# Four-head bands in all attentions, a token-major ternary MLP, and a ring that loads ten expert blocks before the expert choice

## The chip, the cores and the metric

The kernel runs on all 8 cores of one Trainium2 chip, one batch element to each core, with no exchange between them. Each core has TensorE (PE), VectorE (DVE), ScalarE (ACT), GpSimd (POOL) and SyncE (SP), which issues every transfer here. The metric is the device time of the slowest core in microseconds.

## The reference, cut to what matters

A tower of four layers on x of 8 x 256 tokens x 256 channels in float32. Each layer is a token mixer and a channel part, each added to its input after a norm (the first mixer has its own norm behind it). The names on the left are those of the kernel's stages.

```
tok  AFT mixer of 4 heads: y = sigmoid(q) * (ew @ (ek*v)) / (ew @ ek), out projection, + x, layer norm
a0   16 heads of 16: softmax(q k^T / 4 where the Fenwick mask allows, causal) v, projection
f0   W ternary = sign(W) * min(round(|W|/mean|W|), 1) for both matrices; 256 -> 1024, gelu, layer norm, 1024 -> 256
a1   16 heads: softmax(q k^T / 4) v, projection
f1   r = sigmoid(xr Wr); out = r * (relu(xk Wk)^2 Wv), with x shifted by a token mixed in
a2   logits = (q k^T + rel) / 4, causal;  rel[i, j] = q_i . rel_key[j - i + P - 1];  softmax, v, projection
moe  16 experts choose 32 tokens each (top-k of softmax over experts), gelu(x Wg) * (x Wu) Wd, weights,
     scattered back; plus one shared expert on all tokens
a3   k and v from a latent of 64: ((x Wk + x Wv) Wdown) Wupk, Wupv;
     softmax(q k^T / 16 * exp(-0.01 |i - j|)) v, projection
f3   16 experts' q, k, v and o projections of 128 wide, gated per token, one causal attention of width 128
```

## The kernel before, in words

The 256 tokens lie on the 128 partitions in two tiles (TS = 2), the channels in two chunks (KD = 2) where they are turned. h, the residual stream, stays in SBUF throughout. Each stage is a `Stage`: its own PSUM view of eight banks, its own semaphores, five instruction streams written out by hand in the order in which they run, and a barrier at its end that every engine passes, SP too. So what SP has still to issue in a stage holds back the next stage's start. Nothing else orders the work; within a stream the order of the code is the order of the queue.

Every stage starts with `Norm`: statistics by VectorE, a root by ScalarE, then TensorE turns the result; `keep_clock` (L169) gives TensorE filler products meanwhile (they are the L172 rows).

a0, a2 and a3 are `attention` (L357), with three kinds of scores: a0 "mask", a2 "bias" with causal mask, a3 "mult". It works on units of two heads (u), eight of them. q and k, projected to PSUM, are split into a high and a low fp32r part; `selectors` (L322, made by POOL in tok) are matrices by which TensorE copies the high and low parts of two heads into 96 rows (`make_piece`, L555; ScalarE or VectorE brings them to the `Stacks`, L808, L916), so that one product with 96 rows gives the scores of fp32 (L576). Masks are added by products with the identity (L575, L606). In a0 the maxima of the rows (VectorE, L929) are turned by TensorE into two more rows of the stack (L587, L951), then the scores are made again with keys on the partitions (L602), exponentiated (ScalarE, L816) and multiplied by v (L650). In a2 and a3 VectorE writes the scores with bias or factor to SBUF together with the maxima (L942), ScalarE exponentiates (L826), TensorE turns the weights (L635), ScalarE and VectorE copy them (L837, L961), TensorE multiplies v (L650). In a2 the rel products (L616) go to DRAM by SP (L483) and come back skewed by a token per row (L489), a unit at a time in two transfers each way, the reads four units behind the writes.

a1 is `quad_attention` (L1036): four heads (r) at a time, four such quads (n). q and k lie in 32-row bands per head, 16 rows of them zero for the half that isn't the quad's (`Halves`), in fp32, and four products run side by side in the four row bands: scores (L1108), turned maxima (L1120), which VectorE adds into q's bands (L1274), scores by keys (L1130), exponentials (L1227), values (L1144).

f0 is `ternary_mlp` (L1413), the hidden width on the partitions: 32 up products (L1475); layer norm by products with ones for the sums of g and its square (L1485); down products (L1492) of a high and a low part made by ScalarE (L1513) and VectorE (L1539); 2 x 16 products for the constants of the norm's weights and offsets (L1464). The rounding of both matrices lies beside a0: on POOL for the first, on VectorE (L1405, L1406) for the second, in two parts.

The weights of moe and f3 come as 23 blocks of 1.5 MB, each by two transfers (L2301 1 MB, L2305 0.5 MB), into `Ring` (L2261): block 0 is the shared expert, 1 to 16 the experts, 17 to 22 belong to f3. `kept` = 7 slots exist from the start; `kept - late` = 6 blocks are issued in tok behind all other loads (`Early`), one in f1 (`Later`), `extra` = 5 at moe's start; blocks 12 to 16 and then f3's reuse slots as moe frees them. The one slot beside the early six first holds f0's first matrix.

## Time and profile before

| | us |
|---|---|
| median of 3 runs | 423.13 (419.70, 430.02, 423.13) |
| the profiled execution | 419.53 |
| its slowest core's span (core 2, clock 0.877) | 417.7 |
| spans of cores 0, 1, 3, 4, 5, 6, 7 | 411.6, 405.5, 408.6, 406.7, 408.9, 408.9, 403.7 |
| their granted clocks | 0.920, 0.932, 0.877, 0.924, 0.929, 0.924, 0.941 |
| busy on core 2: PE, DVE, ACT, POOL | 347.4 (83%), 201.9 (48%), 172.9 (41%), 82.8 (20%) |
| moved by its DMA engines | 53.57 MB |

The span runs from a core's first to its last instruction. The stages of core 2 start at 0, 38.0, 90.2, 114.9, 152.3, 166.3, 227.3, 298.2 and 345.2 us, read as the first statistics of each norm. In rows of the busy table the clock is a share of TensorE's full 2.4 GHz as the throttle granted it.

### The profile page before, as it was taken

What the parts mean: (1) busy time and instruction counts of PE and PEld (TensorE: products, weight loads), DVE (VectorE), ACT (ScalarE), POOL (GpSimd) and SP (SyncE); (2) the same over time, 40 slices, a digit from 0 to 9 for tenths busy, and PEclk for the clock granted to TensorE, in tenths of its full rate; (3) what the DMA queues carried; (4) which work ended last, traced back from release to release, by engine and by line L of the source; (5) the groups of instructions that cost most, each with busy time, mean ns of one, the idle gap of its engine ahead of it and who ended that gap; (6) DMA issues with size and microseconds to landing.
All of it is one profiled execution on the core that took longest, in us unless ns stands there. A gap on an engine that the chain in (4) does not pass through costs nothing. (4 is left out here: it accounts for less than half of the span.)

```text
span 417.7 us, 6423 instructions; the slowest of 8 cores (403.7 to 417.7 us)
## 1 busy us (share of the span) xinstructions
PE 347.4 (83%) x2251; PEld 267.7 (64%) x2251; DVE 201.9 (48%) x542; ACT 172.9 (41%) x347; POOL 82.8 (20%) x78
## 2 busy tenths in 40 slices
...
GB/s 151 298 205 334 333 222 1 2 4 124 2 128 43 2 47 104 1 179 258 170 2 0 198 326 345 337 339 164 338 368 71 2 2 0 0 2 1 2 0 25
DMA packets 27899, 53.57 MB, mean 128 GB/s; under 512 B 4346, under 2 KB 21051, under 8 KB 25052
## 3 DMA queue, kind: packets, MB, share of 16 engines
...
q8 instruction: 18, 0.29, 0.3%
...
## 5 line engine op out<-in xcount | busy, mean ns | idle before, releaser
L1004 POOL MEMSET a_v<- 128x1024 f32 x3 | 2.9, 951 | 194.8 <-POOLq L93 194.8
L2024 PE MATMUL f_ps<-f_w,f_x 128*128 128x384 f32 x192 | 35.1, 343 | 7.0 <-DVE f_acc L2188 5.4
L2024 PEld LDWEIGHTS f_ps<-f_w,f_x 128*128 128x128 f32 x192 | 34.5, 194 | 7.5 <-issue 7.5
L2242 POOL TENSOR_TENSOR f_w<-ring,f_w 128x768 fp32r<-128x768 f32 x16 | 28.9, 1840 | 52.2 <-ACT f_w L2073 45.8
L172 PE MATMUL a_ps<-ident_load_ident 128*128 128x128 f32 x88 | 16.3, 355 | 17.5 <-PEq L93 17.5
L172 PEld LDWEIGHTS a_ps<-ident_load_ident 128*128 128x128 f32 x88 | 15.3, 266 | 18.7 <-issue 18.7
L2191 DVE SCALAR_TENSOR_TENSOR f_acc<-f_ps,f_rw,f_acc 128x384 f32<-128x384 f32 x30 | 18.1, 617 | 9.8 <-PE f_ps L2024 9.7
L635 PE MATMUL a_ps<-ident_load_ident,a_space 128*128 128x128 f32 x112 | 17.6, 301 | 3.3 <-ACT a_space L826 2.6
L575 PE MATMUL a_ps<-a_maskr,sel_identr 128*128 128x128 f32 (+1 forms) x64 | 18.5, 319 | 2.0 <-ACT stacks_k L808 1.5
L1787 PE MATMUL moe_ps<-ring,moe_xg 128*32 128x512 f32 x128 | 17.6, 700 | 1.1 <-ACT moe_back L1852 1.1
L576 PE MATMUL a_ps<-stacks_k,stacks_q 96*128 96x128 f32 (+1 forms) x64 | 17.9, 300 | 0.0
L172 PE MATMUL f_ps<-ident_load_ident 128*128 128x128 f32 x128 | 17.2, 286 | 0.8 <-PEq L93 0.8
L1918 DVE TENSOR_TENSOR moe_shT<-moe_sact,moe_ps 128x512 f32<-128x512 f32 x4 | 2.7, 687 | 31.1 <-PE moe_ps L1796 15.8
L635 PEld LDWEIGHTS a_ps<-ident_load_ident,a_space 128*128 128x128 f32 x112 | 14.0, 154 | 4.8 <-issue 2.2
L650 PE MATMUL a_ps<-a_space,a_v 128*32 128x256 f32 (+1 forms) x128 | 16.9, 389 | 0.0
L172 PEld LDWEIGHTS f_ps<-ident_load_ident 128*128 128x128 f32 x128 | 16.0, 200 | 1.3 <-issue 1.2
...
L575 PEld LDWEIGHTS a_ps<-a_maskr,sel_identr 128*128 128x128 f32 x64 | 13.7, 214 | 3.9 <-ACT stacks_k L808 2.1
L826 ACT ACTIVATE a_space<-a_bias,a_nmax 128x128 f32<-128x128 f32 (+1 forms) x32 | 11.9, 443 | 6.6 <-DMA a_rel<-a_space 4.7
L2086 ACT ACTIVATE f_w<-ring 128x768 fp32r<-128x768 f32 x14 | 11.3, 837 | 7.7 <-PE f_ps L2024 7.7
L942 DVE CUSTOM_DVE_ANT_0 a_bias<-a_ps,a_bias 128x128 f32<-128x128 f32 (+1 forms) x32 | 9.5, 353 | 9.8 <-PE a_ps L576 5.6
L576 PEld LDWEIGHTS a_ps<-stacks_k,stacks_q 96*128 96x128 f32 x64 | 13.8, 216 | 0.0
(403 smaller groups left out, 806.5 us busy)
## 6 DMA issues: line engine op xcount, KB each, us to landing
...
ring<-in_f_wfcT SPq DMA_DIRECT2D x1, 1024.0 KB, 12.4
...
```

What stands on the lines that cost most here:

```text
L172: nc.tensor.matmul(bank[:, 0:P], ident[:, :], ident[:, :], start=True, stop=True)
L575: nc.tensor.matmul(to, identr[:, :], maskr[:, s, 0:width[s]], start=True, stop=False)
L576: last = nc.tensor.matmul(to, qstack[0:ROWS, u, s * P:(s + 1) * P], kstack[0:ROWS, u, j, 0:width[s]], start=not masked, stop=True)
L635: last = nc.tensor.transpose(ps[:, T_BANKS[(HU * u + j) % len(T_BANKS)], to:to + P], pr[:, u % SLOTS, j, off[s] + k * P:off[s] + (k + 1) * ...
L650: last = nc.tensor.matmul(ps[32 * r:32 * r + 32, O_BANK, first_q[k]:S], v[:, k, HU * u + j, :], prT[:, u % SLOTS, j, koff[k]:koff[k] + S - ...
L826: last = nc.scalar.activation(pr[:, u % SLOTS, j, c], z[:, u % z.shape[1], j, c], ACT.Exp, bias=nmax[:, u, j, s:s + 1], scale=-rest if kin ...
L942: last = nc.vector.tensor_tensor_reduce(z[:, u % z.shape[1], j, c], ps[:, bank + j, c], m, sign, start, op0, op1, nmax[:, u, j, s:s + 1])
L1787: last = nc.tensor.matmul(ps[CAP * j:CAP * (j + 1), bank + n, :], xg[:, k, e, :], ring.weights(1 + e)[n][:, k, :], start=(k == 0), stop=(k ...
L2024: last = nc.tensor.matmul(ps[:, n % RING, 0:QKV], x_parts[a][:, k, s * P:(s + 1) * P], w_parts[b][:, e % SLOTS, k, :], start=(k + i == 0), ...
L2086: nc.scalar.activation(w_parts[0][:, e % SLOTS, :, :], wqkv(e), ACT.Copy).then_inc(w_high, 1)
L2191: last = nc.vector.scalar_tensor_tensor(acc[:, s, :], y, rw[:, s, e:e + 1], acc[:, s, :], ALU.mult, ALU.add)
L2242: nc.gpsimd.tensor_tensor(w_parts[1][:, e % SLOTS, :, :], wqkv(e), w_parts[0][:, e % SLOTS, :, :].bitcast(F32), ALU.subtract)\
```

## The change

`selectors`, `Stacks` and `attention` go. a0 becomes a `quad_attention` with a causal width and a mask, added in by products with the identity ahead of each group of banded products; the two parts of the second ternary matrix are rounded by VectorE ahead of the first bands of k and after the first quad's maxima. a2 and a3 become a new `row_attention`, also four heads at a time in bands, which otherwise keeps the way of a2 and a3 from scores to values. a2's rel products come straight after q's, and the bias goes out and back a quad at a time, one transfer of 768 KB each way. a3 folds its k and v weights, and these with wdown, on TensorE during the norm, in place of POOL's sum and a product on x; POOL negates the maxima. f0 is token-major up to the gelu: VectorE's own statistics over g, TensorE turns g, the constants come from 8 + 2 products. The ring is `kept` = 10, `late` = 2, `extra` = 3: eight blocks in tok, two in f1, three at moe's start, four late ones; the second ternary matrix moves into a ring slot too. a1 gets a changed order of waits around its first turn of the maxima, and the output bias is added to h in place.

```diff
+                if masked:
+                    for r in range(R):
+                        for s in range(TS):
+                            nc.tensor.matmul(ps[:, r, off[s]:off[s] + width[s]], half.identr[:, :], maskr[:, s, 0:width[s]],
+                                             start=(s == 0), stop=False, skip_group_check=True)
                 for s in range(TS):
                     for r in range(R):
-                        last = nc.tensor.matmul(ps[:, r, s * S:(s + 1) * S], q[rows(r), n, s * P:(s + 1) * P], k[rows(r), n, :],
-                                                start=True, stop=True)
...
             def turn_maxima(n):
 
                 pe.wait_ge(max_ready, 2 * n + 2)
                 if n == 0:
-                    pe.wait_ge(v_read, 1)
+                    pe.wait_ge(q_ready, 2)
...
+                else:
+                    pe.wait_ge(v_read, 1)
+                    pe.wait_ge(k_ready_act, 2)
+                if masked:
+                    for r in range(R):
+                        for c in range(TS):
+                            for s in range(first_q[c] // P, TS):
+                                to = koff[c] + s * P - first_q[c]
+                                nc.tensor.matmul(ps[:, KEYS + r, to:to + P], maskr[:, s, c * P:(c + 1) * P], half.identr[:, :],
+                                                 start=(s == 0), stop=False, skip_group_check=True)
                 for c in range(TS):
                     for r in range(R):
-                        last = nc.tensor.matmul(ps[:, KEYS + r, c * S:(c + 1) * S], k[rows(r), n, c * P:(c + 1) * P], q[rows(r), n, :],
-                                                start=True, stop=True)
+                        last = nc.tensor.matmul(ps[:, KEYS + r, koff[c]:koff[c] + S - first_q[c]], k[rows(r), n, c * P:(c + 1) * P],
+                                                q[rows(r), n, first_q[c]:S], start=not masked, stop=True, skip_group_check=masked)
...
+            if masked:
+                lw.wait(dve)
+                nc.vector.tensor_copy(maskr[:, :, :], w[f"{name}_matrix"][:, :, :]).then_inc(mask_ready, 1)
             nc.vector.memset(nmax[:, :, :, :], 0.0).then_inc(nmax_cleared, 1)
+            if aside is not None:
+                aside.round_on_dve(dve, 0)
             dve.wait_ge(nmax_cleared, 1)
...
                 add_rows(n)
+                if n == 0 and aside is not None:
+                    aside.round_on_dve(dve, 1)
...
+def row_attention(nc, w, h, ident, one, half, name, scale, kind, causal=False, scratch=None, loads=()):
...
+                for step in range(QUADS + 1):
+                    if step < QUADS:
+                        sp.wait_ge(rel_act, step + 1)
+                        sp.wait_ge(rel_dve, step + 1)
+                        sp.dma_start(flat(step, 0, R * W), rel_out[:, step, :, :].rearrange("p r c -> p (r c)")).then_inc(rel_sent[step], 16)
+                    if step >= 1:
+                        sp.wait_ge(rel_sent[step - 1], 16)
+                        sp.dma_start(z[:, step - 1, :, :].rearrange("p r c -> p (r c)"), flat(step - 1, P - 1, R * W - 1)).then_inc(bias_in[step - 1], 16)
...
+            if latent:
+                lw.wait(pe)
+                for m in range(KD):
+                    for c in range(KD):
+                        for i, t in enumerate("kv"):
+                            last = nc.tensor.matmul(ps[:, LAT_BANKS[0], m * D + c * P:m * D + (c + 1) * P], w[f"{name}_w{t}"][:, c, m * P:(m + 1) * P],
+                                                    ident[:, :], start=(i == 0), stop=(i == 1))
+                last.then_inc(sum_done, 1)
+                pe.wait_ge(sum_read, 1)
...
+            def rel_products(n):
+                wait_q(n)
...
+                for s in range(TS):
+                    for r in range(R):
+                        last = nc.tensor.matmul(ps[:, 4 * (n % 2) + r, off[s]:off[s] + width[s]], q[rows(r), n, s * P:(s + 1) * P],
+                                                w[f"{name}_rel"][rows(r), n % 2, S - width[s]:S], start=True, stop=True)
+                last.then_inc(rel_done, 1)
...
+            if relative:
+                project(0, Q_BANKS[0], f"{name}_wq", q_done)
+                project(1, Q_BANKS[1], f"{name}_wq", q_done)
+                for n in range(QUADS):
+                    rel_products(n)
+                pe.wait_ge(rel_act, 3)
+                pe.wait_ge(rel_dve, 3)
+                project(0, K_BANKS[0], f"{name}_wk", k_done)
+                project(1, K_BANKS[1], f"{name}_wk", k_done)
+                for s in range(TS):
+                    for c in range(KD):
+                        last = nc.tensor.matmul(ps[:, V_BANK, s * D:(s + 1) * D], xT[:, c, s * P:(s + 1) * P], w[f"{name}_wv"][:, c, :],
+                                                start=(c == 0), stop=(c == KD - 1))
+                last.then_inc(v_done, 1)
...
+                project(0, Q_BANKS[0], f"{name}_wq", q_done)
+                pe.wait_ge(lat_read, 1)
+                nc.tensor.matmul(ps[:, K_BANKS[0], 0:S], w[f"{name}_wupk"][:, 0:P], latT[:, :], start=True, stop=True).then_inc(k_done, 1)
+                project(1, Q_BANKS[1], f"{name}_wq", q_done)
+                scores(0)
+                nc.tensor.matmul(ps[:, K_BANKS[1], 0:S], w[f"{name}_wupk"][:, P:2 * P], latT[:, :], start=True, stop=True).then_inc(k_done, 1)
+                pe.wait_ge(q_act, 2)
+                for s in range(TS):
+                    last = nc.tensor.matmul(ps[:, V_BANK, s * D:(s + 1) * D], latT[:, s * P:(s + 1) * P], w[f"{name}_wupv"][:, :],
...
+            for n in range(QUADS):
+                if n + 1 < QUADS:
+                    scores(n + 1)
+                else:
+                    turn(0)
+                    turn(1)
+                transpose_weights(n)
+                if n >= 1:
+                    values(n - 1)
+            turn_back(0)
+            values(QUADS - 1)
...
+            def exp(n, r):
+                if relative:
+                    act.wait_ge(max_ready, R * n + r + 1)
+                else:
+                    act.wait_ge(max_negated, 2 * n + r // 2 + 1)
...
+            if latent:
+                for n in range(QUADS):
+                    for i in range(2):
+                        pool.wait_ge(max_ready, R * n + 2 * i + 2)
+                        pair = nmax[:, n, 2 * i:2 * i + 2, :]
+                        nc.gpsimd.tensor_scalar(pair, pair, -1.0, None, ALU.mult).then_inc(max_negated, 1)
...
-            def constants(n):
-
-                for k in range(KF):
-                    for part in range(2):
-                        last = nc.tensor.matmul(ps[:, C_BANK, n * D:(n + 1) * D], ternary.lnwb[part][:, n, k:k + 1].broadcast_to([P, P]),
-                                                proj3[:, k, :], start=(k + part == 0), stop=(k + part == KF))
-                last.then_inc(c_done, 1)
...
-                for row, t in zip(SUM_ROWS, (gT[:, k, :], g2T(k, 1)[:, 0, :])):
-                    last = nc.tensor.matmul(ps[row:row + 32, SUM_BANK, 0:S], ones[:, 0:32], t,
-                                            start=(k == 0), stop=(k == KF - 1), skip_group_check=True)
-                if k == KF - 1:
-                    last.then_inc(sums_done, 1)
...
+            def turn(k):
+
+                pe.wait_ge(g_ready, 2 if k < KF // 2 else 4)
+                if k == 0:
+                    pe.wait_ge(x_ready, 1)
+                if k == 3:
+                    pe.wait_ge(c_read, 2)
+                if k >= 6:
+                    pe.wait_ge(gw_ready, k - 4)
+                for s in range(TS):
+                    last = nc.tensor.transpose(ps[:, T_BANKS[k], s * P:(s + 1) * P], g[:, s, k * P:(k + 1) * P], ident[:, :])
+                last.then_inc(turned, 1)
...
-        ring = Ring(nc, ctx, dram, kept=7, late=1, extra=5)
+        ring = Ring(nc, ctx, dram, kept=10, late=2, extra=3)
...
-        load("f0", "f0_wprojT", [P, 8, D], rows(dram["f0_wprojT"]))
+        w["f0_wprojT"] = ring.space[ring.early + 1][:, 0:8 * D].rearrange("p (k n) -> p k n", k=8)
+        w["ternary_low1"] = ring.space[ring.early + 1][:, 8 * D:12 * D]
+        load("f0", "f0_wprojT", [P, 8, D], rows(dram["f0_wprojT"]), place="f0_wprojT")
...
-        attention(nc, w, h, ident, one, sel, "a0", 0.25, causal=True, kind="mask", stacks=stacks, aside=ternary)
+        quad_attention(nc, w, h, ident, one, half, "a0", 0.25, causal=True, masked=True, aside=ternary)
...
-        scratch = nc.dram_tensor("a2_rel", (HEADS // 2, 2, TS, P, S), F32).ap()
-        attention(nc, w, h, ident, one, sel, "a2", 0.25, causal=True, kind="bias", relative=True, scratch=scratch, stacks=stacks)
+        scratch = nc.dram_tensor("a2_rel", (4, P, 4 * (P + S)), F32).ap()
+        row_attention(nc, w, h, ident, one, half, "a2", 0.25, "bias", causal=True, scratch=scratch)
...
-        attention(nc, w, h, ident, one, sel, "a3", 1.0 / 16.0, kind="mult", latent=True, stacks=stacks)
+        row_attention(nc, w, h, ident, one, half, "a3", 1.0 / 16.0, "mult")
```

TensorE in a0, the end of one group of scores and what follows it (`a_maskr` the mask, `a_prT` the exponentials, `a_nmax` the maxima). Before:

```order
L575 MATMUL a_ps<-a_maskr,sel_identr 128x256
L576 MATMUL a_ps<-stacks_k,stacks_q 128x256
L587 MATMUL a_ps<-ident_load_ident,a_nmax 2x128 x4
L650 MATMUL a_ps<-a_prT,a_v 32x256 x2
L650 MATMUL a_ps<-a_prT,a_v 32x128 x2
L602 MATMUL a_ps<-stacks_q,stacks_k 128x256
L606 MATMUL a_ps<-sel_identr,a_maskr 128x128 x2
L602 MATMUL a_ps<-stacks_q,stacks_k 128x128
L606 MATMUL a_ps<-sel_identr,a_maskr 128x128
```

and now:

```order
L437 MATMUL a_ps<-a_k,a_q 128x256 x4
L465 MATMUL a_ps<-half_identr,a_maskr 128x128 x12
L469 MATMUL a_ps<-a_q,a_k 128x256 x4
L469 MATMUL a_ps<-a_q,a_k 128x128 x4
L483 MATMUL a_ps<-a_prT,a_v 32x256 x4
L483 MATMUL a_ps<-a_prT,a_v 32x128 x4
L449 MATMUL a_ps<-ident_load_ident,a_nmax 128x128 x2
```

The pieces between (`sel_q`, `sel_k`) are gone, masks come as one run ahead of four side-by-side products, and a group covers four heads in place of two.

TensorE in f0, from the up products on. Before:

```order
L1475 MATMUL f_ps<-f_xT,ternary_fc 128x256 x32
L1464 MATMUL f_ps<-ternary_proj,ternary_lnwb 128x256 x16
L1485 MATMUL f_ps<-f_gT,ternary_ones 32x256
L1485 MATMUL f_ps<-ternary_low,ternary_ones 32x256
L1492 MATMUL f_ps<-ternary_proj,f_gw 128x256 x4
L1485 MATMUL f_ps<-f_gT,ternary_ones 32x256
```

and now:

```order
L1257 MATMUL f_ps<-ternary_fc,f_xT 128x512 x12
L1271 MATMUL f_ps<-ident_load_ident,f_g 128x128 x6
L1257 MATMUL f_ps<-ternary_fc,f_xT 128x512 x4
L1271 MATMUL f_ps<-ident_load_ident,f_g 128x128 x6
L1278 MATMUL f_ps<-ternary_proj,f_gw 128x256 x8
L1271 MATMUL f_ps<-ident_load_ident,f_g 128x128 x2
L1278 MATMUL f_ps<-ternary_proj,f_gw 128x256 x4
```

The products with `ternary_ones` and the second run of constants are gone, and turns of g stand between up and down products.

SP in a2, part of the bias's way to DRAM (`a_rel`) and back. Before:

```order
L483 DMA a_rel<-a_space 128x2x128
L483 DMA a_rel<-a_space 128x2x256
L489 DMA a_bias<-a_rel 128x2x128
L489 DMA a_bias<-a_rel 128x2x256
L483 DMA a_rel<-a_space 128x2x128
L483 DMA a_rel<-a_space 128x2x256
```

and now, the whole of it:

```order
L745 DMA a_rel<-a_rel_out 128x1536 x2
L748 DMA a_z<-a_rel 128x1536
L745 DMA a_rel<-a_rel_out 128x1536
L748 DMA a_z<-a_rel 128x1536
L745 DMA a_rel<-a_rel_out 128x1536
L748 DMA a_z<-a_rel 128x1536 x2
```

Thirty-two transfers have become eight, and the first read stands behind two writes in place of ten.

## Rows read from the trace of the kernel before

**Rows 1.** Busy table by stage: time; PE, PEld, DVE, ACT, POOL busy; clock, DMA share, GB/s.

```profile
0.00:38.00 38.00, 22.43 (x71) 16.87 (x71) 12.67 (x36) 13.85 (x24) 6.94 (x21) 0.86 0.91 237
38.00:90.20 52.20, 46.95 (x358) 39.01 (x358) 26.52 (x49) 20.66 (x44) 19.24 (x11) 0.97 0.40 136
90.20:114.90 24.70, 21.43 (x161) 16.51 (x161) 12.75 (x32) 10.99 (x23) 1.66 (x1) 1.00 0.27 55
114.90:152.30 37.40, 30.35 (x271) 20.49 (x271) 17.98 (x36) 16.73 (x35) 2.72 (x5) 0.86 0.24 48
...
166.30:227.30 61.00, 55.20 (x327) 44.74 (x328) 30.56 (x108) 30.74 (x69) 2.29 (x3) 0.74 0.41 105
227.30:298.20 70.90, 56.94 (x385) 32.43 (x385) 17.73 (x48) 14.86 (x28) 0.08 (x1) 0.78 0.91 279
298.20:345.20 47.00, 43.30 (x282) 32.31 (x282) 28.95 (x108) 30.29 (x68) 3.47 (x4) 0.94 0.36 132
```

**Rows 2.** Timeline at tok's end: start, duration, engine, line, operation, idle before it.

```profile
27.82 0.43 SPq L2301 DMA_DIRECT2D ring<-in_ring  x1
...
35.37 2.17 SPq L2305 DMA_DIRECT2D ring<-in_ring  x1
...
37.99 0.75 DVE L144 BATCH_NORM_STATS2 a_ln_stats<-h 128x6 f32<-128x256 f32 x2 [5.91 <-PEq L93]
```

**Rows 3.** Busy table, the 5 us around a0's start.

```profile
35.00:40.00 5.00, 2.01 (x9) 2.04 (x10) 1.94 (x5) 0.20 (x1) 1.99 (x3) 0.50 1.00 349
```

**Rows 4.** Timeline of a0: VectorE's rounding, two neighbouring TensorE products.

```profile
43.34 1.59 DVE L1405 TENSOR_SCALAR ternary_low<-f_f_wprojT,ternary_limit 128x1024 f32<-128x1024 f32 x1
...
49.46 0.28 PE L576 MATMUL a_ps<-stacks_k,stacks_q 96*128 96x256 f32 x1
49.58 0.28 PE L575 MATMUL a_ps<-a_maskr,sel_identr 128*128 128x256 f32 x1
```

**Rows 5.** TensorE's timeline in a1, one cycle over four heads.

```profile
135.00 0.49 PE L1120 MATMUL a_ps<-ident_load_ident,a_nmax 128*128 128x128 f32 x2
135.65 1.35 PE L1108 MATMUL a_ps<-a_k,a_q 32*128 32x256 f32 x16 [0.17 <-ACT a_oT L1231]
...
138.39 1.26 PE L1144 MATMUL a_ps<-a_prT,a_v 128*32 128x256 f32 x16 [0.34 <-issue]
139.58 0.49 PE L1120 MATMUL a_ps<-ident_load_ident,a_nmax 128*128 128x128 f32 x2
```

**Rows 6.** TensorE's timeline in f0, two periods of the down products.

```profile
103.51 0.74 PE L1492 MATMUL f_ps<-ternary_proj,f_gw 128*128 128x256 f32 x4
...
104.74 0.74 PE L1492 MATMUL f_ps<-ternary_proj,f_gw 128*128 128x256 f32 x4
```

**Rows 7.** Timeline of a2, and its busy table from 200 to 205 us.

```profile
178.79 6.65 SPq L483 DMA_DIRECT2D a_rel<-a_space  x10
...
193.62 0.28 DVE L942 CUSTOM_DVE_ANT_0 a_bias<-a_ps,a_bias 128x128 f32<-128x128 f32 x1
...
202.24 0.29 DVE L942 CUSTOM_DVE_ANT_0 a_bias<-a_ps,a_bias 128x128 f32<-128x128 f32 x1 [2.07 <-DMA a_bias<-a_rel]
...
200.00:205.00 5.00, 5.00 (x26) 3.80 (x26) 1.84 (x10) 4.49 (x13) 0.00 (x0) 0.52 0.94 252
```

**Rows 8.** ScalarE's timeline in a3.

```profile
303.09 0.38 ACT L767 ACTIVATE a_xT<-a_ps 128x256 f32<-128x256 f32 x1 [0.84 <-PE a_ps L164]
...
318.74 3.29 ACT L826 ACTIVATE a_space<-a_z,a_nmax 128x256 f32<-128x256 f32 x8
...
335.91 0.57 ACT L837 ACTIVATE a_space<-a_ps 128x512 f32<-128x512 f32 x1
```

**Rows 9.** Timeline of moe: SP and TensorE on core 2, then TensorE on core 0.

```profile
291.92 1.04 SPq L2301 DMA_DIRECT2D ring<-in_ring  x1
...
288.38 1.99 PE L1813 MATMUL moe_ps<-moe_eo,moe_back 128*128 128x256 f32 x8
...
272.34 6.23 PE L1787 MATMUL moe_ps<-ring,moe_xg 128*32 128x512 f32 x32 [5.66 <-DMA ring<-in_ring]
```

1229 lines of the change are left out of this document (499 added, 730 removed).

## The prediction, made before the changed kernel was run

> **What bounds the kernel now.** I read the stages first. Each stage is closed by a barrier of all engines, SP among them, so the time is a sum of stages, and each has its own limit [rows 1]. TensorE is busy 47 of 52 us in a0, 21 of 25 in f0, 55 of 61 in a2 and 43 of 47 in a3: there the order and number of its products count. In tok it is busy 22 of 38, in moe 57 of 71, and the DMA share is 0.91 in both: there loads count.
>
> Next the timeline at tok's end. VectorE's last work is over 5.91 us before a0 begins. SP is what is late: a ring issue took 0.43 us at 27.82 but 2.17 us at 35.37, the last one, and a0 starts at 37.99 as soon as that is out [rows 2]. The transfers run at 349 GB/s at that time [rows 3], so I read the long issues as a queue that takes a new transfer only as it drains. In moe the end looks the same: TensorE's last product ends at 288.38 + 1.99 = 290.4, SP still issues blocks for f3 from 291.92 on, and a3 starts at 298.2 [rows 1, 9]. On core 0, whose clock is higher, TensorE also stands 5.66 us for a ring transfer [rows 9].
>
> **tok: +8.9 us.** Eight blocks go out ahead of a0 in place of six, that is four more issues, plus one small load (bvT). Nothing follows them but the barrier, so each lies on the path. At the last price, 4 x 2.1 + 0.5 = 8.9. If the queue were not fuller at the end, 5 x 0.47 = 2.4; if it drains at 349 GB/s, 3.15 MB take 9.0, with bvT 9.5. I take 8.9, since the last issues already pay that price. POOL and VectorE lose their selectors here, which costs and gains nothing: both wait for SP.
>
> **a0: -6.7 us.** The pieces (q and k split into high and low, selected, copied) go; four heads are multiplied at a time in 32-row bands. a1 is such a stage already, without mask: its cycle between two turns of maxima is 139.58 - 135.00 = 4.6 us, its scores take 1.35 us for 16 products [rows 5], its whole 37.4 [rows 1]. a0 adds to a cycle 8 + 12 mask products, whose pitch is 0.12 to 0.17 us [rows 4], 2.5 us; the causal width saves about a third of a us in each of the three banded parts; with the fixed parts and about 0.3 us at each change of shape, TensorE needs 6.2 a cycle. Three cycles between the first and the last turn: +4.8; the last keys' masks +0.8. VectorE rounds a piece of the MLP's weights between the norm and the bands of k: its first instruction takes 1.59 us [rows 4], the second I count alike; less what the narrower maxima give, +2.5. The second rounding lies behind cycle 0 at about 6.0 us, just under TensorE's 6.2; a little more, and it is on the path. 37.4 + 4.8 + 0.8 + 2.5 = 45.5 for 52.2. Bounds: shape changes at 0.5 us each with three more of them a cycle -3; all hidden -10.
>
> Each of these stages now goes from full-array masks to 32-row bands and back several times a quad. a1's row shows 0.34 us of standing still before such a change, charged to nothing else [rows 5], and the sum uses 0.3. The Trainium skill, TensorEngine Tiling (Array Packing), Key Properties, says that changing the tiling mode drains the TensorE; this speaks against the change, and the trace agrees that a change costs something. What it would do at worst is the first rival.
>
> **f0: -6.0 us.** On the path go the products with ones: of a period of 104.74 - 103.51 = 1.23 us [rows 6] only the part of the four down products stays (4 x 0.12), times 8: -5.9. The second run of 16 constant products goes too, 1.9 us at the pitch of 0.12 [rows 4]; 16 transposes of g come, at about the same 2 us. At the end some fixups fall away, about -1; VectorE's eight low parts at 0.5 to 0.6 and the statistics become the new pace, about +1. Bounds -7.5 (VectorE hidden) and -4.
>
> **a1: -1.0**, from a wait on v that moves behind the first turn; 0 to -2. **f1 and f3: 0**: the two blocks in f1 (before: one) take 3.15 MB, 9 us at 349 GB/s, within its 14.0 and hidden by the 27 us until a2's own transfers matter.
>
> **a2: -9.4 us** (core 2, whose granted clock is 0.74 here [rows 1]). The first maxima come 193.62 - 166.3 = 27.3 us after the start [rows 7]: behind pieces of q and k and the first trips of the bias through DRAM, the first of which is issued at +12.5 [rows 7]. Now rel products start straight after q's bands; four of them with their evacuation and one round trip give about 22. Then four quads at 5.5 (8 masks 1.2, scores 1.2, 12 transposes 1.9, values 1.2) for the 6.0 that two pairs take, and a drain of 10.7 for 11.6: about 51.6. Bounds: nothing of the lead -4, a lead of 19 -13.
>
> **a3: -7.5 us.** The first exponential starts 318.74 - 298.2 = 20.5 us in, the last copy between them is at 335.91 [rows 8]: 17.2 us of pace, 9.3 of drain. The pace stays: ScalarE has 32 exponentials and 8 copies of the same size in both, about 17.5. The lead falls: q and k need no pieces, wk + wv and wdown are folded by TensorE under the norm, latent keys come from x at once. The copy of x ends 5.3 us after the start [rows 8]; then, sized like their kin of a1 and of a3 before, latent product and copy 1.6, bands 1.9, scores 1.4 [rows 5] and two heads' maxima 1.7 follow. POOL's negation, which no row shows, lies between 0.15 (its smallest instruction) and 1.3 (its add of 512 columns); 0.5, as the tile is tiny. Together 12.4. If the lead gives only half, -4; -9 at best. Here the Trainium skill's PSUM Bottleneck section of the same page fits: tiling speeds TensorE up but not the evacuation. By rows that is why no faster pace stands in the sum.
>
> **moe: -4.5 us.** Three blocks at the start for five, four late for five: 4.7 MB less. The last four f3 blocks wait for the last experts, before and after. Their seven issues ran 291.92 to 297.7, 5.8 us; with an empty queue 3.5 to 4 from 288.4: -4.5, between -2 and -6. The waits of the faster cores for a transfer go as well (5.66 on core 0), but core 2 sets the end.
>
> **Sum**: 8.9 - 6.7 - 6.0 - 1.0 - 9.4 - 7.5 - 4.5 = -26.2. The profiled execution took 419.5 (span 417.7 and 1.8 around it): 393.3. Of the three runs shown, one is at 419.7 and the median is 0.9% over the profiled one, so the median of the new kernel may lie up to 3 us over the sum. I say **393**.
>
> **Rivals.** (1) Shape changes and bank waits eat half of what bands give in a0, a2 and a3: a quad has about four changes, twelve quads; if each stands 0.5 us instead of 0.3 and holds the next load of weights as long, 48 x 0.2 = 10 us: about 403. For it: the gaps of rows 5; against: a1 runs so, at 4.6 a quad. (2) The queue takes short issues to the end since the ring's rows are alike: tok +2.4, about 386. For it: 0.43 at 27.82; against: the two last issues. (3) The bias trip bounds a2: 6.3 MB at 252 GB/s [rows 7] issued from +11.5 on ends at +36.5; last maxima and drain make it 50, equal to the forecast; if the skewed reads of 6 KB rows run at half, +14: about 405. For it: VectorE's 2.07 us wait for a transfer [rows 7]. Against it: a pair of heads needed four transfers of 128 and 256 KB, and four heads now two of 768 KB, so there are fewer and larger pieces. (4) **Slower**: TensorE's clock. In the 5 us around a0's start TensorE is busy 2.0 us and the granted clock is 0.50, the 1.2 GHz level of its two [rows 3]; with tok's end 15 us of standing still, and bands that fill a quarter of the array, the clock could stay there through a0, a2 and a3. Then 5.9 a quad in a0 doubles (+22), a2's goes from 0.74 to 0.50 (+10), a3's 4.6 doubles (+17): about 442. From 38 us of these 49 on, the kernel is slower by 2%. Against it: a1 with the same bands was granted 0.86, f0 1.00 [rows 1].
>
> **Chances.** The forecast 0.62, 385 to 401; rival 1 0.13, rival 2 0.10, rival 3 0.09, rival 4 0.03; 0.03 for something else. The range from 378 to 408 takes in the first four with the bounds of a0, a2 and a3 on one side together. Under 2% a measurement of this kernel tells little from no change (runs of before lie 2.5% apart); 2% below 423.1 is 414.7. Faster 0.93, same 0.04, slower 0.03.
>
> **What would show it.** tok should end near 47 us with SP's four extra issues at 2 us each; a0 46 long with turns of maxima 6.2 apart; f0 near 18.7; a2's first maxima at +22 and 5.5 a quad; a3's first exponential at +12.4; moe's gap before a3 under 3 us. A granted clock of 0.50 in a band stage, first maxima in a2 after +27, or a0 cycles over 7 us would each prove a term wrong; tok at 41 proves rival 2.

## The result, and the profile after

The changed kernel takes 400.06 us (median of 4 runs, 399.11 to 403.08), the one before 422.16 beside it (4 runs, 419.7 to 430.02). The ratio is 0.950, with a 95% interval of 0.935 to 0.965: faster by 5%. The forecast was 393 with a range of 378 to 408. The profiled execution took 399.5 us.

The slowest core is not the one it was, which the sum had not reckoned with. Before, core 2 was the slowest at 417.7; now core 1 is, at 397.6, and core 2 ends at 385.1. In most executions of either kernel one or two pairs of cores are granted a lower clock than the rest and end last, so stages are compared below by their medians over the cores. The busy table of core 2 by stage, to be laid beside [rows 1] (time; PE, PEld, DVE, ACT, POOL busy; clock, DMA share, GB/s), in the order tok, a0, f0, a1, then (f1 left out) a2, moe, a3, f3:

```profile
0.00:45.40 45.40, 23.79 (x71) 17.38 (x71) 12.93 (x37) 10.07 (x22) 1.45 (x5) 0.80 0.89 266
45.40:88.20 42.80, 38.42 (x350) 30.64 (x350) 19.94 (x40) 14.82 (x35) 20.25 (x14) 0.90 0.49 168
88.20:107.20 19.00, 15.89 (x97) 13.29 (x97) 12.14 (x33) 11.04 (x23) 0.00 (x0) 0.91 0.28 70
107.20:141.10 33.90, 27.19 (x271) 18.97 (x272) 17.92 (x36) 16.65 (x35) 2.71 (x5) 1.00 0.20 55
...
153.56:201.70 48.14, 37.27 (x343) 26.49 (x344) 25.50 (x102) 26.52 (x62) 2.89 (x6) 0.96 0.39 132
201.70:260.90 59.20, 48.58 (x385) 29.24 (x384) 17.50 (x47) 14.53 (x28) 0.00 (x0) 0.93 0.76 253
260.90:311.10 50.20, 39.67 (x260) 26.30 (x260) 24.40 (x98) 26.52 (x61) 4.71 (x14) 0.78 0.39 126
311.10:385.00 73.90, 60.31 (x339) 56.60 (x339) 47.49 (x110) 29.87 (x55) 46.38 (x34) 0.93 0.01 4
```

The stages of all eight cores, measured from the first instruction of one norm to that of the next, are the yardstick for the rest of this text. Medians over the cores, in us:

| stage | before | after | change | core 2 alone | forecast |
|---|---|---|---|---|---|
| tok | 38.3 | 47.3 | +9.0 | +7.4 | +8.9 |
| a0 | 52.3 | 42.2 | -10.1 | -9.4 | -6.7 |
| f0 | 24.8 | 18.9 | -5.9 | -5.7 | -6.0 |
| a1 | 35.3 | 33.9 | -1.4 | -3.5 | -1.0 |
| f1 | 12.9 | 12.5 | -0.4 | -1.6 | 0 |
| a2 | 56.3 | 51.0 | -5.3 | -13.0 | -9.4 |
| moe | 67.5 | 58.3 | -9.2 | -11.5 | -4.5 |
| a3 | 47.0 | 49.2 | **+2.2** | +3.0 | **-7.5** |
| f3 | 73.3 | 74.0 | +0.7 | +1.6 | 0 |

How far such a median can be trusted is shown by a second execution of the changed kernel (`again`, below): a2 48.4, moe 60.1, a3 50.2, f3 76.1, up to 2.6 us away, and the other stages within 1.

**tok's end** on core 2, the answer to [rows 2, 3] (start, duration, engine, line; then the ten microseconds from 35 as a busy table):

```profile
33.84 1.53 SPq L2121 DMA_DIRECT2D ring<-in_ring  x1
...
37.13 3.82 SPq L2121 DMA_DIRECT2D ring<-in_ring  x1
...
43.15 1.77 SPq L2121 DMA_DIRECT2D ring<-in_ring  x1
45.37 0.75 DVE L151 BATCH_NORM_STATS2 a_ln_stats<-h 128x6 f32<-128x256 f32 x2 [13.57 <-PEq L100]
```

```profile
35.00:45.00 10.00, 0.00 (x0) 0.00 (x0) 0.00 (x0) 0.00 (x0) 0.00 (x0) 0.50 0.99 341
```

No compute engine does anything for ten microseconds. SP's issues, 0.4 to 0.8 us until 33, take 1.5 to 3.8 at the end, and a0 starts as the last is out. The pause has a second price: a0's first 5 us run wholly at the 1.2 GHz level.

```profile
45.40:50.40 5.00, 5.00 (x23) 5.00 (x24) 2.62 (x10) 2.22 (x5) 3.68 (x6) 0.50 0.99 334
```

**a0**, one full cycle over four heads on TensorE (compare a1's cycle in [rows 5]):

```profile
69.08 0.44 PE L449 MATMUL a_ps<-ident_load_ident,a_nmax 128*128 128x128 f32 x2
69.74 1.16 PE L433 MATMUL a_ps<-a_maskr,half_identr 128*128 128x128 f32 x8 [0.23 <-ACT a_oT L573]
70.83 0.94 PE L437 MATMUL a_ps<-a_k,a_q 32*128 32x128 f32 x16
71.70 1.55 PE L465 MATMUL a_ps<-half_identr,a_maskr 128*128 128x128 f32 x12
73.18 0.94 PE L469 MATMUL a_ps<-a_q,a_k 32*128 32x256 f32 x16
74.05 0.86 PE L483 MATMUL a_ps<-a_prT,a_v 128*32 128x256 f32 x16
74.84 0.44 PE L449 MATMUL a_ps<-ident_load_ident,a_nmax 128*128 128x128 f32 x2
```

The cycle is 5.76 us (5.2 to 5.8 over the stage), for a forecast of 6.2. The five groups alternate between the full array and 32-row or 32-column bands, and follow each other almost without a hole. Twelve masks are 73.18 - 71.70 = 1.48 us. The single starts that the trace has inside this run are 0.112 us apart, and 12 x 0.112 = 1.34, so about 0.14 us is left for the ways into and out of it; from the last mask to the first banded product it is 0.20.

**a2**'s first exchange through DRAM, the answer to [rows 7]; the stage starts at 153.56:

```profile
164.97 0.32 SPq L748 DMA_DIRECT2D a_z<-a_rel  x1
...
170.99 0.29 DVE L1066 CUSTOM_DVE_ANT_0 a_z<-a_ps,a_z 128x128 f32<-128x128 f32 x1 [5.04 <-DMA a_z<-a_rel]
```

First maxima at +17.4 on this core (before +27.3, forecast +22). By the medians over the cores it is +18.0 for +23.8 before. VectorE had stood 5.0 us, and the transfer came last; the experiment with a smaller exchange, below, shows that TensorE's scores would have come only some 0.5 us earlier.

**moe**'s end, the answer to [rows 9]:

```profile
255.06 1.99 PE L1626 MATMUL moe_ps<-moe_xn,moe_back 128*128 128x256 f32 x8
...
258.83 1.26 SPq L2130 DMA_DIRECT2D ring<-in_ring_tail  x1
...
260.87 0.55 PE L757 MATMUL a_ps<-ident_load_ident,a_a_wk 128*128 128x128 f32 x1 [3.82 <-PEq L100]
```

TensorE stands 3.8 us there for 7.8 before. No core waits for a ring transfer inside moe any more; before, TensorE did so on six of the eight, for 4.1 to 7.9 us in all on each (core 0's longest stands in [rows 9]), and on cores 2 and 3 not at all.

**a3**, ScalarE on core 4, the answer to [rows 8]; the stage starts at 263.2:

```profile
267.00 0.60 ACT L944 ACTIVATE a_sumT<-a_ps 128x512 f32<-128x512 f32 x1 [2.33 <-PE a_ps L757]
267.49 0.20 ACT L146 ACTIVATE a_ln_std<-a_ln_std 128x2 f32<-128x2 f32 x1
...
271.35 0.36 ACT L952 ACTIVATE a_xT<-a_ps 128x256 f32<-128x256 f32 x1
...
290.73 0.38 ACT L1001 ACTIVATE a_q<-a_ps 128x256 f32<-128x256 f32 x1 [1.84 <-PE a_ps L864]
...
297.10 0.38 ACT L1001 ACTIVATE a_q<-a_ps 128x256 f32<-128x256 f32 x1 [1.84 <-PE a_ps L864]
```

Three things differ from the forecast. The norm's root stands behind the copy of the folded weights (+4.3; before +2.4) and x is copied at +8.2 (before +4.8). The first exponential is at 280.62, +17.4 for a forecast of +12.4. And the cycle is 297.10 - 290.73 = 6.37 us for four heads, with 1.84 us of ScalarE waiting for the values' product in each; the forecast had 17.2 / 4 = 4.3.

One more view explains a part of the first two: the first 15 us of a3 on core 4, before and after.

```profile
286.20:301.20 15.00, 14.62 (x74) 11.95 (x75) 6.54 (x14) 7.41 (x14) 3.40 (x4) 0.85 1.01 345
```

```profile
263.20:278.20 15.00, 12.96 (x58) 9.54 (x58) 4.70 (x13) 5.58 (x11) 2.92 (x6) 0.58 1.00 314
```

Both start at the 1.2 GHz level after TensorE's pause. The old form had a product for TensorE nearly all the time (14.62 of 15 us, 4.6 of them the fillers of `keep_clock`, which the new a3 doesn't have in its norm) and was granted 0.85 in the mean; the new one has holes and is granted 0.58, that is, nearly all of its lead runs at 1.2 GHz. Over the eight cores it is 0.77 to 1.00 before and 0.52 to 0.66 after.

### The profile page after: what moved, and what is told of

Its sections match the earlier page's. It is cut to its first block and busy times, and to the rows that moved or that the text cites. A ratio compares the mean times of both kernels' runs of the same rounds, so it can differ in the third digit from the quotient of the medians.

```text
span 397.6 us, 6076 instructions; the slowest of 8 cores (380.3 to 397.6 us)
## 1 busy us (share of the span) xinstructions
PE 312.9 (79%) x2173; PEld 235.5 (59%) x2173; DVE 183.8 (46%) x515; ACT 155.2 (39%) x322; POOL 78.2 (20%) x78
## 5 line engine op out<-in xcount | busy, mean ns | idle before, releaser
L1837 PEld LDWEIGHTS f_ps<-f_w,f_x 128*128 128x128 f32 x192 | 39.7, 228 | 4.3 <-issue 4.3
L182 PE MATMUL a_ps<-ident_load_ident 128*128 128x128 f32 x66 | 10.3, 315 | 22.7 <-PEq L100 22.7
L986 ACT ACTIVATE a_z<-a_z,a_nmax 128x128 f32<-128x128 f32 (+1 forms) x64 | 25.3, 472 | 5.0 <-DVE a_nmax L1066 4.8
L850 PE MATMUL a_ps<-ident_load_ident,a_z 128*128 128x128 f32 x112 | 20.2, 325 | 4.8 <-ACT a_prT L997 2.4
L182 PEld LDWEIGHTS a_ps<-ident_load_ident 128*128 128x128 f32 x66 | 9.5, 225 | 23.5 <-issue 23.5
L569 ACT ACTIVATE a_prT<-a_ps 128x384 f32<-128x384 f32 (+1 forms) x32 | 15.5, 547 | 20.0 <-PE a_ps L469 20.0
L850 PEld LDWEIGHTS a_ps<-ident_load_ident,a_z 128*128 128x128 f32 x112 | 14.8, 164 | 11.4 <-ACT a_z L986 8.7
L182 PEld LDWEIGHTS f_ps<-ident_load_ident 128*128 128x128 f32 x118 | 17.4, 230 | 1.3 <-issue 1.1
L1731 DVE TENSOR_TENSOR moe_shT<-moe_sact,moe_ps 128x512 f32<-128x512 f32 x4 | 2.8, 688 | 27.6 <-PE moe_ps L1609 15.7
L1066 DVE CUSTOM_DVE_ANT_0 a_z<-a_ps,a_z 128x128 f32<-128x128 f32 (+1 forms) x32 | 9.2, 354 | 12.8 <-PE a_ps L826 6.5
L1066 DVE CUSTOM_DVE_ANT_0 a_z<-a_ps,a_a_matrix 128x256 f32<-128x256 f32 x32 | 11.3, 421 | 4.0 <-PE a_ps L826 4.0
L1876 PE MATMUL f_ps<-f_wo,f_ao 128*128 128x512 f32 x48 | 12.9, 435 | 0.0
L826 PE MATMUL a_ps<-a_k,a_q 32*128 32x256 f32 (+1 forms) x128 | 10.6, 457 | 1.5 <-DVE a_nmax L1066 1.5
## 6 DMA issues: line engine op xcount, KB each, us to landing
ring<-in_ring SPq DMA_DIRECT2D x22, 512.0 KB, 12.5
```

The costliest lines, as they stand in the source:

```text
L182: nc.tensor.matmul(bank[:, 0:P], ident[:, :], ident[:, :], start=True, stop=True)
L569: nc.scalar.activation(prT[:, n % 2, r, :], ps[:, KEYS + r, 0:W], ACT.Exp, scale=scale).then_inc(exp_done, 1)
L826: last = nc.tensor.matmul(ps[:, r, off[s]:off[s] + width[s]], q[rows(r), n, s * P:(s + 1) * P], k[rows(r), n, 0:width[s]], start=latent, s ...
L850: last = nc.tensor.transpose(ps[:, T_BANKS[i % len(T_BANKS)], to:to + P], z_of(n)[:, r, off[s] + c * P:off[s] + (c + 1) * P], ident[:, :])
L986: last = nc.scalar.activation(z_of(n)[:, r, c], z_of(n)[:, r, c], ACT.Exp, bias=nmax[:, n, r, s:s + 1], scale=-1.0 if relative else 1.0)
L1066: last = nc.vector.tensor_tensor_reduce(z_of(n)[:, r, c], ps[:, r, c], other, *how, nmax[:, n, r, s:s + 1])
```

## The experiments

The theories that they were to tell apart: for tok, that SP's issues are the whole of its length; for a3, **L**, that the copy of the folded sums holds up the norm; **K**, that the clock does; and **O**, that ScalarE's place for the copy of the values (behind the fourth exponential of the next quad) stretches the cycle.

### The same kernel again, and the ring three ways

`again` is the changed kernel unaltered, as the measure for the runs beside it.

> The changed kernel once more, as the common yardstick of this group. Both theories: 398 to 402 us, tok 43 to 54 us on its cores, a3 46 to 51.

`ring_6_2` issues six blocks in tok and two in a0; `ring_0_8` all eight in a0:

```diff
         class Early:
             def start(self, sp):
-                for n in range(ring.early):
+                for n in range(0):
+                    ring.load(sp, n)
+
+        class InA0:
+            def start(self, sp):
+                for n in range(0, ring.early):
                     ring.load(sp, n)
```

> The last two of the eight early blocks are issued by SP in a0 in place of tok. Theory Q (the issues at tok's end wait for a full queue, and nothing else holds a0 back): tok ends at 34 to 41 us as in the kernel before, 8 to 9 us earlier than now, a0 stays at 42, the whole is 8 us faster than the changed kernel. Rival T (tok's end is late for another reason, the load of rounding or the bvT transfer): tok stays over 43 and nothing is won. Rival G (the gain is given back in a0, whose SP now ends late): a0 grows to 50.

> All eight early blocks are issued in a0. Theory Q: tok ends with VectorE's last product, at about 32 us on a core like core 2, 12 to 18 us earlier than now; SP's issues last until about the same absolute time as now, 45 to 55 us, well before a0's end, so a0 stays at 42. Whole: 12 to 15 us faster than the changed kernel, since the cores with the latest tok are among the slowest. Rival G: a0's own reads are held up by the transfers beside it, a0 46 or more and the gain under 8.

`ring_8_2_5` keeps eight blocks before the choice of experts in place of ten:

```diff
-        ring = Ring(nc, ctx, dram, kept=10, late=2, extra=3)
+        ring = Ring(nc, ctx, dram, kept=8, late=2, extra=5)
```

> The split of the ring nearly as before: six blocks in tok, two in f1, five at moe's start, four late. It undoes the two earlier blocks alone. Theory Q with moe bounded by transfers: tok 8 to 9 us shorter, moe 3 to 6 us longer (3.15 MB more to move in it at 340 GB/s take 9.2 us, part of it idle before), so 3 to 5 us faster than the changed kernel in all: the two blocks cost more in tok than they give in moe. Rival M (moe needs them): moe grows by 9 us and all is as fast as the changed kernel.

| kernel | median us (range, runs) | tok | a0 | moe |
|---|---|---|---|---|
| before | 420.46 (413.06 to 433.59, 7) | | | |
| again | 397.78 (390.27 to 407.4, 4) | 47.4 | 41.6 | 60.1 |
| ring_6_2 | 392.63 (382.08 to 394.73, 4) | 38.0 | 41.5 | 57.7 |
| ring_0_8 | 388.87 (383.41 to 393.08, 6) | 31.5 | 40.8 | 58.5 |
| ring_8_2_5 | 393.11 (387.51 to 397.93, 5) | 37.5 | 41.5 | 63.5 |

(Stages are medians over the cores of the one profiled execution.) In `ring_0_8` VectorE's last work of tok and the start of a0 are 0.6 us apart, and the issues lie under a0's norm:

```profile
31.58 0.49 DVE L321 SCALAR_TENSOR_TENSOR h<-h,tok_rstd,tok_b_vecs 128x256 f32<-128x256 f32 x1
...
32.67 0.75 DVE L151 BATCH_NORM_STATS2 a_ln_stats<-h 128x6 f32<-128x256 f32 x2 [0.60 <-PEq L100]
...
33.51 0.33 SPq L2117 DMA_DIRECT2D ring<-in_ring  x1
```

What follows. The two blocks cost 9.4 us in tok, the term's 8.9. Moved into a0 they cost nothing there (41.5 for 41.6) nor in moe: the change gave away 9 us that it did not need to, and the old six blocks another 6.5. By the medians of whole runs `ring_0_8` gains 8.9 us on `again`, with ranges that overlap, and by the two profiled executions 19; the stage's 16 lie between. In all six executions of `ring_0_8` some cores were granted under 0.87, in two of four of `again`; these cores end last, so less than the 16 us shows in the kernel's time. Why they are more often there isn't shown. Two blocks fewer before the choice save the same 9.9 in tok but cost 3 to 5 in moe (63.5 for 60.1 and 58.3). So moe goes by how much is loaded ahead: 67.5 with seven blocks (in the kernel before), 63.5 with eight, 58 to 60 with ten. The ratio of `ring_8_2_5`, 0.941 (0.923 to 0.960), can't be told from that of `again`, 0.944 (0.922 to 0.966); the stages show what the whole run does not.

### a3: what holds the first exponential

`a3_std` puts the norm's root ahead of the copy of the sums:

```diff
                 norm.load_table()
+                norm.std_on_act(act)
                 act.wait_ge(sum_done, 1)
                 nc.scalar.activation(sumT[:, :, :], halves(ps[:, LAT_BANKS[0], :]), ACT.Copy).then_inc(sum_read, 1)
-                norm.std_on_act(act)
```

> ScalarE takes the root of a3's norm ahead of the copy of the folded k and v weights; nothing else is changed. Theory L (a3's lead is late because that copy, which waits for TensorE's fold, stands ahead of the root in ScalarE's queue): the copy of x ends 6 us after a3's start in place of 8.5, the first exponential comes 1.5 to 3 us earlier than +17.4, and a3's median over the cores falls from 49.2 to about 47. Rival K (the clock sets the lead): TensorE's products at the 1.2 GHz level take the time anyway, the first exponential moves by less than 1 us.

Measured: 395.91 us (391.44 and 400.37, beside 420.1 of before), a3 at 48.3 for 49.2 (50.2 in `again`). The copy of x ends 7.4 us after the start for 8.5, not the 6 that L expected, and the median of the first exponential is +17.7 for +17.4: no gain. The cores fall in two groups: on four the first exponential comes at +15.8 to 16.4, on the other four at +18.9 to 19.1. The busy table of the first 15 us of core 4 (+15.8), then of core 0 (+19.0):

```profile
257.20:272.20 15.00, 12.56 (x64) 9.03 (x64) 6.15 (x20) 6.21 (x13) 2.93 (x6) 0.77 0.99 335
```

```profile
266.60:281.60 15.00, 12.55 (x46) 8.59 (x50) 4.31 (x12) 5.69 (x11) 2.92 (x6) 0.62 0.98 352
```

Same program, same busy time, but 64 rows of products in the one and 46 in the other; what differs is the granted clock. L gave 1 to 2 us of stage time, within what two executions of one kernel differ by, and mostly fell; the two groups speak for K. The product on x, behind a hole of 1.76 us, takes 1.94 us on both, here on core 0:

```profile
274.21 1.94 PE L909 MATMUL a_ps<-a_xT,a_down 128*64 128x256 f32 x4 [1.76 <-ACT a_xT L952]
```

`a3_std_fill` adds to it constant products of the identity in TensorE's three waits (6, 4 and 6 of them; the trace has two rows for each), which change nothing of the result:

```diff
                 last.then_inc(sum_done, 1)
+                keep_clock(nc, ps[:, 4, :], ident, 6)
                 pe.wait_ge(sum_read, 1)
...
                 last.then_inc(down_done, 1)
+                keep_clock(nc, ps[:, 4, :], ident, 4)
                 norm.turn_on_pe(pe, [ps[:, X_BANKS[0], :], ps[:, X_BANKS[1], :]], ident, xt_done)
+                keep_clock(nc, ps[:, 4, :], ident, 6)
```

> As the run with the root first, and TensorE makes 6 + 4 + 6 filler products where it waits in a3's fold and norm. Theory K (the first 10 us of a3 run at the 1.2 GHz level since TensorE has pauses there): the clock rises earlier, projections take 1.0 us in place of 2.0, a3 another 1 to 2 us shorter than without fillers. Rival: the level stays as it is until after the norm whatever TensorE does, and the fillers cost up to 1 us.

Core 7, first 15 us, and on TensorE a fill with the products behind it:

```profile
269.10:284.10 15.00, 14.98 (x96) 12.56 (x96) 6.24 (x20) 6.33 (x13) 2.92 (x6) 0.86 0.95 375
```

```profile
272.66 1.75 PE L182 MATMUL a_ps<-ident_load_ident 128*128 128x128 f32 x12
...
277.90 1.08 PE L912 MATMUL a_ps<-a_xT,a_down 128*64 128x256 f32 x4
```

The granted clock of this stretch is 0.81 to 0.89 on all eight cores, the first exponential at +15.4 to 16.6 on all eight (median +15.7 for +17.7), and a3 at 45.8 for 48.3. The product on x takes 1.08 us for 1.94, the first with wq 1.13 (1.67 and 2.08 on the two cores above): the extra 16 products, which stand in waits, pay for themselves. K is shown, as 2.5 us of the stage. The whole kernel took 401.67 us (399.52 and 403.81), more than without, and a3 isn't where it went: four cores of the profiled run had clocks of 0.81 to 0.84 over the whole of it, with moe at 64 to 67 and f3 at 79 to 80. Whether the fillers have a part in that, two executions don't tell; the run with all three edits, below, has them too and no such core.

### a3 and a2: where ScalarE copies the values

`row_order` moves that copy from behind the fourth exponential of the next quad to behind the second of the one after:

```diff
                 exp(n, 0)
                 exp(n, 1)
+                if n >= 2:
+                    copy_o(n - 2)
...
                 copy_weights(n, 0)
-                if n >= 1:
-                    copy_o(n - 1)
+            copy_o(QUADS - 2)
```

> ScalarE copies a quad's output one quad later, behind the next two heads' exponentials, in a2 and a3. Theory O (the 6.4 us a quad in a3 come from ScalarE standing 1.8 us before that copy, whose values product TensorE queues behind all transposes of the next quad): the cycle falls to 5.0 to 5.5 us, a3's median from 49.2 to 45 to 46, a2's by 1 to 2. Rival B (the three banks for turned weights set the pace, each waiting for ScalarE's copy): the cycle stays over 6 and a3 moves by less than 1 us.

ScalarE in a3, core 4:

```profile
283.80 0.38 ACT L1001 ACTIVATE a_q<-a_ps 128x256 f32<-128x256 f32 x1 [0.20 <-PE a_ps L864]
...
288.58 0.38 ACT L1001 ACTIVATE a_q<-a_ps 128x256 f32<-128x256 f32 x1 [0.19 <-PE a_ps L864]
```

The cycle is 4.78 us for 6.37, the wait 0.2 for 1.84. a3 falls from 49.2 to 44.4 (50.2 in `again`), a2 from 51.0 to 46.9 (48.4 in `again`). The run: 392.52 (385.9 and 399.14). O is shown. The copy waits for the values' product, TensorE has that product queued behind the last transposes of the next quad, and these wait for a copy that ScalarE makes just before, as the changed kernel's a3 shows on core 4:

```profile
295.40 0.63 PE L850 MATMUL a_ps<-ident_load_ident,a_z 128*128 128x128 f32 x4 [0.71 <-ACT a_prT L997]
295.96 1.07 PE L864 MATMUL a_ps<-a_prT,a_v 128*32 128x256 f32 x16
```

So ScalarE stood still for 1.84 us once a quad.

### The new a3 in the old kernel

> The kernel before, with a3 alone in the new form. If the forecast for a3 held and something else in the changed kernel slows a3 down (its clock, the ring), a3 is 39 to 42 us here and the whole 6 us faster than before. If the new form itself is no better (theory L and O together), a3's median is 48 to 50 for 47.0 and the whole within 1% of before.

The edit replaces only the call of a3 in the kernel before by the changed kernel's function. Measured: 427.94 us (419.72 to 429.67, 4 runs) beside 420.1 of before (410.23 to 435.42, 6). a3 takes 47.7 for 47.0, first exponential at +16.3 to 20.1, clock of the first 15 us at 0.50 to 0.61 on seven cores. So the late lead, the low clock and the missing gain are the new form's own, and not something that the rest of the change (the blocks, the earlier moe) does to it; of the +2.2 of the changed kernel +0.7 is here, and the difference is within what two executions differ by. That the whole run is 8 us longer isn't told by the stages' medians (within 3 us of before, both ways). In the profiled execution core 0 ends last, and it had 63.1 us in a0 at a granted clock of 0.75, where six of the other cores took 52 to 54; the ranges overlap, and this stays open.

### Parts together

`ring_0_8_order` is `ring_0_8` with `row_order`; `ring_0_8_order_fill` adds `a3_std_fill`.

> All eight early blocks issued in a0, and ScalarE's later output copy in a2 and a3. The two savings are in different stages, so they should add: tok -16, a3 -4.5, a2 -2 against the changed kernel, together some 20 us: 378 to 384 us, tok 31 to 32, a3 near 44.4. If they do not add, some shared limit (the slowest core's clock) sets the end.

> The same with the root first and the fillers in a3. Theory K: the first exponential on all cores at +15.3 to +16.5 and none at +19, a3 about 42.5, 2 us less than without. Rival: the fillers cost clock elsewhere, and the whole is no faster than without them.

| kernel | median us (range, runs) | tok | a2 | moe | a3 | f3 |
|---|---|---|---|---|---|---|
| before | 423.93 (418.59 to 448.5, 11) | | | | | |
| ring_0_8_order | 386.37 (379.1 to 398.14, 8) | 32.0 | 47.5 | 57.8 | 44.7 | 73.8 |
| ring_0_8_order_fill | 368.62 (363.28 to 377.15, 4) | 32.0 | 47.0 | 58.4 | 42.5 | 73.9 |

The last beats both kernels: 0.87 of before by the medians, with no overlap of the ranges. By the stages' medians the two rows of this table differ by about 3 us in all, 2.2 of it in a3 (42.5 for 44.7). The other 15 us of its lead are no work saved: in the profiled run of `ring_0_8_order` six cores end at 355 to 364 us and two, at clocks of 0.82 and 0.86, at 377 and 378; in the other all eight are granted 0.93 to 0.96 and end at 351 to 361. Each of the eight executions of `ring_0_8_order` has cores under 0.87, none of the four with the fill has. Whether the fill keeps cores from the lower clock or the runs fell so by luck is not settled: `a3_std_fill` had the same fill and cores at 0.81 to 0.84.

### a0 without masks

The products with `half_identr` in a0 are left out.

> Left out of the computation: the mask products in a0. If masks cost by their pitch alone, 8 x 0.14 + 12 x 0.12 = 2.6 us a cycle of 5.76, the cycle falls to a1's kind of bound (maxima chain, 3.5 to 4) and a0 from 42 to about 35. If changes of shape between full-array masks and bands cost 0.3 us each as the forecast had it, another 0.6 to 1.2 a cycle go with them, and TensorE's rows show the bands closer together.

One run: 389.49 us, a0 at 39.5 for 41.6 to 42.2. VectorE on core 3:

```profile
59.18 0.74 DVE L1204 TENSOR_SCALAR ring<-ring,ternary_limit 128x1024 f32<-128x1024 f32 x1
59.96 2.02 DVE L1205 SCALAR_TENSOR_TENSOR ternary_proj<-ring,ternary_limit 128x1024 fp32r<-128x1024 f32 x1
62.01 1.82 DVE L616 TENSOR_REDUCE a_nmax<-a_ps 128x4 f32<-128x512 f32 x2
...
66.24 1.82 DVE L616 TENSOR_REDUCE a_nmax<-a_ps 128x4 f32<-128x512 f32 x2 [1.20 <-PE a_ps L437]
```

With 2.6 us of TensorE's 5.8 gone, cycles only fall to between 4.4 and 5.5 us. The first is held by VectorE's rounding of the MLP's weights (0.74 and 2.02 us back to back, the maxima right behind), the second runs in part at 1.2 GHz after that hole (0.67 in the mean), the later ones by the chain from scores over maxima, turns and exponentials back to the scores. So TensorE's product count is the bound of a0 only down to about 4.4 a cycle; the expected 35 us was wrong. In the changed kernel, masks in place, that rounding (0.77 and 1.28 us on core 2) isn't what the second turn of the maxima waits for.

### a2 with a smaller exchange

Of each row of 1536 columns 320 go out and 192 come back, and GpSimd clears the rest of `z` first.

> Left out of the computation: most of a2's bias; a fifth of its columns goes to DRAM and an eighth comes back. Theory: the round trip sets the first maxima at +17 (VectorE waits 5 to 6.7 us for a transfer) and on the cores with the later trips also the second and third quad. Then the first maxima come as the first scores end, at about +16 to +16.5, and a2 falls by 1 to 4 us from 51. Rival: a2 is paced by its order of copies, and falls under 1 us.

One run: 403.15 us, and a2 longer: 55 us on six of eight cores, 47.0 and 47.2 on cores 0 and 4. Core 2, then core 4:

```profile
155.38 5.87 DVE L1033 CAST a_maskr<-a_a_matrix 128x512 fp32r<-128x512 f32 x1
155.75 5.22 POOL L1126 MEMSET a_z<- 128x6144 f32 x1
```

```profile
151.00 0.76 DVE L1033 CAST a_maskr<-a_a_matrix 128x512 fp32r<-128x512 f32 x1
151.41 5.51 POOL L1126 MEMSET a_z<- 128x6144 f32 x1
```

The memset that I added spoiled most of the experiment: on six cores the cast takes 5.1 to 5.9 us and ends within 0.3 us of the memset, on two its usual 0.76. The starts don't tell which: on cores 0, 1, 4 and 5 alike the cast starts 0.41 us ahead, and it is held on 1 and 5 alone. With the 5.1 us taken off, the six cores come to some 50. On the two that were spared VectorE doesn't wait for the transfer any more, but it waits for TensorE's scores nearly as long, core 4:

```profile
164.11 0.29 DVE L1068 CUSTOM_DVE_ANT_0 a_z<-a_ps,a_z 128x128 f32<-128x128 f32 x1 [4.53 <-PE a_ps L828]
```

That is +16.9, and in the changed kernel the first maxima come at +17.1 to 19.1. So of its waits of 4.7 to 6.7 us before them only 0.2 to 2.2 are the exchange's. The stage takes 47.0 and 47.2 on these two cores, for 47.5 to 52.6 on the eight of the changed kernel; what the later quads owe to the exchange isn't shown by two cores of one execution.

## Why the prediction was right, and where it was wrong

The range held the time, and the sign and the likeliest case held, the last by luck: 400.06 lies 1 us inside the end of its 385 to 401 and nearer to rival 1's 403, whose mechanism is out. The forecast was 7 us under the median, and this is a net of larger misses that partly cancel.

- **tok, +8.9: as it said** (+9.0; `ring_6_2` gives the 9.4 back). Rival 2, short issues to the end, is out: tok ends at 47.3 and not at 41.
- **a0, -6.7: mechanism right, size too small** (-10.1; 42.2 us for 45.5). The largest mis-sized term is the first one, a1's 37.4 us and 4.6 a cycle: they are core 2's, which was granted 0.81 in these cycles. Core 4 had the full clock there, took 34.8 and needs 12.2 for three cycles, not 13.8:

```profile
111.00:145.80 34.80, 27.32 (x270) 18.84 (x271) 17.87 (x34) 16.60 (x35) 2.73 (x5) 1.00 0.17 52
...
122.24 0.41 PE L1120 MATMUL a_ps<-ident_load_ident,a_nmax 128*128 128x128 f32 x2 [0.78 <-ACT a_v L1220]
...
134.43 0.44 PE L1120 MATMUL a_ps<-ident_load_ident,a_nmax 128*128 128x128 f32 x2
```

  a0's three take 16.25 on core 2, so 34.8 + 4.1 + 0.8 = 39.7. The rest up to 42.2 I have not split: it holds VectorE's first rounding (0.62 and 1.28 us, where two at the 1.59 of [rows 4] were counted) and the start at the 1.2 GHz level; without the pause (`ring_0_8`) a0 takes 40.8. A change of shape costs about 0.1 us where the sum used 0.3. The second rounding stayed off the path, as the sum had it.
- **f0, -6.0**: -5.9. **a1, -1.0**: -1.4.
- **a2, -9.4: the stage's length was near, the gain not.** Forecast 51.6, median 51.0 (48.4 in `again`). But the 61.0 that I took it from was core 2's, whose clock was 0.74 there; the median of before is 56.3, so the gain is 5.3. It is all in the lead (+18.0 for +23.8 by the medians; forecast +22 for core 2's +27.3). The sum has a slip too: 22 + 4 x 5.5 + 10.7 is 54.7, not 51.6. Rival 3 gave a stage of 65 and is out; the bias trip costs 0.2 to 2.2 us at the first maxima. The pace was 5.4, as forecast 5.5, but not for the reason given: ScalarE stood 1.5 us of each quad before the misplaced copy, and with that moved a quad takes 4.5.
- **moe, -4.5: mis-sized** (-9.2). I priced only SP's tail (5.8 us down to 3.5 to 4; measured pause of TensorE 7.8 down to 3.8, which is that term). What I left out is TensorE's waits for ring transfers inside the stage, since core 2 had none: six cores had 4.1 to 7.9 us of them before, and none has any now. Core 2 itself gained 11.5, of which the tail is 4.0; what else differs there is its clock, granted 0.78 before and 0.93 after. 4.7 MB fewer to load are 13.5 us at the 349 GB/s of [rows 3], an upper end that should have stood in the range of the term; the series with 7, 8 and 10 blocks shows 67.5, 63.5 and 58.3.
- **a3, -7.5: the failed step** (+2.2). The sum had "the pace stays" and "first exponential at +12.4". The pace rose from 17.2 / 4 = 4.3 to 6.4 since the copy of the values waits for TensorE (theory O, 4.8 us of the stage); the lead lasted 17.4 and not 12.4, in part since its products were priced at full clock while TensorE, idle between them, stayed at its 1.2 GHz level (theory K, 2.5 us of stage time with the fill). POOL's negation took 0.22 for the 0.5 allowed. Corrected by both, the stage takes 42.5, more than the forecast of 39.5, and the 3 us lie in the lead: the first exponential is at +15.4 there. That chain I have not taken apart; a term that the sum doesn't have is ScalarE's table load of 1.28 us, which in the new order stands between the copies of the folded wdown and of x.
- **Rival 4** was right in kind and wrong in place: a0, a1 and a2 were granted 0.87 to 1.00 on the eight cores, so bands do not hold the clock down for a stage. Behind a pause or holes it is low: a0's first 5 us at 0.50 to 0.65, and a3's lead. Rival 1 is out by a0's rows.
- **The slowest core.** The sum was core 2's, and by its own account core 2 saved 32.6 us. The kernel saved 20 since another core now ends last: core 1 loses 12.5 to it, of which 5.3 in tok, 2.2 in moe and 4.6 in f3, which it runs at a lower clock (core 2 has 0.93 there, above):

```profile
319.00:397.00 78.00, 68.69 (x339) 65.05 (x339) 46.09 (x111) 29.97 (x55) 46.23 (x34) 0.77 0.01 4
```

Before, core 2 had carried just such a handicap (0.74 in a2, 0.78 in moe). A gain measured against a handicapped core is partly the handicap, which the next run gives to another.
